# A kernel of cross attention and a routed FFN: the order of small routing products on TensorE and of routing steps on VectorE, and one weight split moved to an earlier step

**Profiler page.** The page is one execution under the profiler, slowest core; times in us unless marked ns, Lnnn a source line. Parts: engine busy times, 40 slices in busy tenths (PEclk is TensorE's granted clock), DMA queues, the critical chain, the costliest instruction groups (busy, mean ns, idle before and its releaser), DMA issues.

```text
span 154.8 us, 2762 instructions
## 1 busy us (share of the span) xinstructions
PE 119.8 (77%) x737; PEld 101.0 (65%) x737; DVE 111.9 (72%) x319; ACT 95.0 (61%) x261; POOL 86.1 (56%) x119
## 2 busy tenths in 40 slices
PE   0266024996995899889999999988999999887710
PEld 0124012874884678666687899978999999875500
DVE  1977899869956949967898899994656555413694
ACT  3343972961758769787875667774667776665000
POOL 6799604208367776287757778885455555561000
PEclk9999999999998579999999999999999999999996
DMA  5899999999999992452134347443433210002963
GB/s 176 271 386 387 319 331 320 254 404 397 403 395 397 403 349 84 132 62 56 48 91 128 103 135 168 137 114 105 121 91 76 79 48 5 0 0 67 373 244 132
DMA packets 21359, 30.14 MB, mean 195 GB/s; under 512 B 7288, under 2 KB 15676, under 8 KB 21216
## 3 DMA queue, kind: packets, MB, share of 16 engines
q1 hardware_dynamic: 17328, 24.68, 47.3%
q0 software_dynamic: 4016, 5.29, 12.5%
HBM read 20.43 MB, written 13.33 MB: 218 GB/s over the span
## 4 chain that ended last, share of the span: by engine, by line
PE 52%; DVE 23%; issue 7%; POOL 6%; DMA 5%; ACT 4%; DVEq 0%; POOLq 0%; SPq 0%; ACTq 0%
PE bank L1001 14%; PE bank L872 8%; PE bank L990 4%; PE bank L1014 4%; PE bank L979 4%; DVE x L689 4%; PE bank L885 4%; DVE r L560 2%; DMA lo_raw<-y_pairs 2%; PE bank L1032 2%; PE bank L1028 2%; PE bank L1031 2%; PE bank L1029 2%; PE bank L1030 2%; PE bank L857 2%
## 5 line engine op out<-in xcount | busy, mean ns | idle before, releaser
L326 POOL DMA_INDIRECT y_pairs<-mx,ints x31 | 35.0, 1128 | 21.7 <-ACT mx L503 12.5
L872 PE MATMUL bank<-r,sw 128*128 128x256 f32 (+1 forms) x96 | 26.8, 433 | 2.7 <-DVE h_plain L604 2.7
L1001 PE MATMUL bank<-w_hi,xT 128*128 (+1 forms) x92 | 24.0, 342 | 1.1 <-DVE w_lo L590 1.1
L872 PEld LDWEIGHTS bank<-r,sw 128*128 128x128 f32 (+1 forms) x96 | 19.3, 209 | 7.7 <-DVE h_plain L604 3.9
L308 POOL DMA_INDIRECT x_slots<-r x16 | 16.3, 1020 | 9.7 <-issue 5.0
L488 ACT ACTIVATE q_ctx<-bank 128x176 f32<-128x176 f32 x31 | 9.8, 317 | 15.3 <-PE bank L1001 12.4
L320 POOL DMA_INDIRECT x_slots<-r,ints x14 | 14.7, 1047 | 7.0 <-issue 3.7
L779 DVE TENSOR_TENSOR q_ctx<-q_ctx,bank 128x176 f32<-128x176 f32 x31 | 10.4, 337 | 10.4 <-ACT q_ctx L488 9.7
L392 ACT ACTIVATE r<-x,small 128x256 f32<-128x256 f32 x16 | 8.7, 593 | 14.3 <-POOL small L300 14.3
L1001 PEld LDWEIGHTS bank<-w_hi,xT 128*128 128x128 f32 x92 | 14.9, 189 | 1.5 <-issue 1.3
L1001 PE MATMUL bank<-w_lo,xT 128*128 (+1 forms) x46 | 14.8, 322 | 0.0
(11 more groups left out here) (139 smaller groups left out, 306.6 us busy)
## 6 DMA issues: line engine op xcount, KB each, us to landing
lo_raw<-weights_dram SPq DMA_DIRECT2D x16, 480.0 KB, 11.9
x_slots<-lo_raw SPq DMA_DIRECT2D x1, 4144.0 KB, 23.3
xg<-x_slots SPq DMA_DIRECT2D x31, 128.0 KB
hi_raw<-weights_dram SPq DMA_DIRECT2D x16, 128.0 KB, 12.1
lo_raw<-y_pairs SPq DMA_DIRECT2D x4, 512.0 KB, 5.0
sw<-shared_dram SPq DMA_DIRECT2D x1, 1088.0 KB, 8.7
x<-x_dram SPq DMA_DIRECT2D x4, 256.0 KB, 2.9
r<-context_dram SPq DMA_DIRECT2D x2, 512.0 KB, 6.6
```

The lines of the kernel that those rows point to most:

```text
L326: pool.indirect_dma_start(y_dram, bass.IndirectOffsetOnAxis(ap=dest_of[:, j:j + 1], axis=0), yo[:, j % YSLOT, :], None, bounds_check=TOPK ...
L872: last = mm(up_ps[n % 2][0:m, part * S:(part + 1) * S], sw[:, w0:w0 + m], xT_all[:, b, c, :], start=(c == 0), stop=(c == DC - 1))
L1001: last = mm(to, half[:, n % 2, c * P:(c + 1) * P], wt[:, bass.ds(e * row + c * UP, UP)], start=(q == 0), stop=(q == 3 * DC - 1))
```

**Timings so far.**

- time, median of 3 runs: 157.32 us (157.15 to 157.39)
- the profiled execution: time, span: 156.51 us, 154.8 us
- busy: TensorE, VectorE, ScalarE, GpSimd: 77%, 72%, 61%, 56%
- chain that ended last, by engine: TensorE 52%, VectorE 23%, GpSimd 6%, DMA 5%, ScalarE 4%, issue 7%
- TensorE from 48.5 to 51.0 us: idle until `choose(3)` is done
- granted TensorE clock: 1.00 to 49.0 us, 0.50 from 49.5 to 56.0 us, 1.00 from 63.0 us
- `root(7)` on GpSimd starts: 42.88 us
- wait of the slot loads for the 16 indirect writes ends: 62.8 us
- first expert step's product on TensorE: 70.45 us

**Reference program.**

```python
x = x + fp8_quant_dequant(layernorm(x)) @ fp8_quant_dequant(ctx) + mask   # 4 x 256 x 256
t = layernorm(x)
scores = softmax(t @ gate_w.T)                       # 16 experts
weights, indices = top_k(scores, 2)
for e in range(16):
    w_e = sum(where(indices == e, weights, 0))
    y = y + ((silu(t @ w1[e].T) * (t @ w3[e].T)) @ w2[e].T) * w_e
z = (silu(t @ sw1.T) * (t @ sw3.T)) @ sw2.T          # the shared FFN
out = x + y + z
```

**Patch.** Three things are moved. On TensorE `prefix(1)` stands ahead of `attention(3)`, `prefix(2)` ahead of `shared_down(0)`, and `shared_up(4)` stands ahead of `prefix(3)`. On VectorE `round_ctx(3)` goes ahead of `slots(0)`, `shared_mul(0)` ahead of `attend(2)`, `choose(1)` ahead of `round_x(3)`, and `slots(1)` from behind `attended_moments(3)` to a place ahead of `attend(3)`; three low units of the down products change places with `add_z(0)`, `choose(3)` and `slots(3)`. In `LO_AT`, step 5 has two low units in place of one and step 14 none in place of one; the units between them each move up by one place. Nothing is added or taken away.

```diff
-LO_AT = {-1: 1, **{s: 2 - s % 2 for s in range(RAW)}, **{s: 1 for s in range(RAW, E - 1)}}
+LO_AT = {-1: 1, **{s: 2 - s % 2 for s in range(RAW)}, RAW - 3: 2, **{s: 1 for s in range(RAW, E - 2)}}
...
             attended_moments(1)
             choose(0)
             round_x(2)
+            round_ctx(3)
             slots(0)
-            round_ctx(3)
+            shared_mul(0)
             attend(2)
             attended_moments(2)
-            shared_mul(0)
+            choose(1)
             round_x(3)
-            choose(1)
             shared_mul(1)
+            slots(1)
             attend(3)
             attended_moments(3)
             shared_mul(2)
-            slots(1)
             choose(2)
             slots(2)
             shared_mul(3)
-            down_lo(0)
+            down_lo(0, 1)
             add_z(0)
             choose(3)
-            down_lo(1)
+            down_lo(2)
             slots(3)
-            down_lo(2, 3, 4)
+            down_lo(3, 4)
...
             shared_up(1)
             shared_up(2)
+            prefix(1)
             attention(3)
             turn_t(4)
             turn_t(5)
-            prefix(1)
             gate_logits(4)
             gate_logits(5)
             shared_up(3)
+            prefix(2)
             shared_down(0)
             turn_t(6)
             turn_t(7)
-            prefix(2)
             gate_logits(6)
             gate_logits(7)
+            shared_up(4)
             prefix(3)
-            shared_up(4)
             shared_up(5)
```

**Outcome.** The edit cost 0.6% of the run time.

The changed kernel takes 158.39 us (median) where the kernel before takes 157.16 us beside it: a ratio of 1.006, 95% interval 1.0037 to 1.0083. It is slower by about 0.6%. Two of its 20 executions (161.19 and 162.12 us) fell in a slower state; the ratio and the ranges here leave them out, the median of 158.39 us does not (without them it is 158.32 us). The other 18 lie further apart than before: from 156.88 to 158.98 us, against 156.87 to 157.87 us. Five of them, up to 157.46 us, are as fast as the kernel before; 13 lie between 157.89 and 158.98 us.

What follows compares the result with a forecast made beforehand. Routing and its indirect writes set when the expert steps start: 0.8 us later, less 1.1 us from the low unit, plus 0.3 us, nearly nil at 157.3 us; near-even half clock made it 157.9 us, 8 in 10 between 156.2 and 159.9.

Steps and rivals of the forecast that it cites:

- the late start: Start of the expert steps, behind spill_ready: about 0.8 us later, from 1.4 us of shift less 0.6 us.
- the low unit: Expert steps: tile 16 no longer waits for the last one, giving 1.1 us, less 0.3 us around tile 9.
- the half clock: TensorE after some 2 us idle ahead of shared_up(8): 1.7 us for that product, more for shared_down; near an even chance.
- The late layer norm piece: root(7) on GpSimd, started at 42.88 us before: it and all later writes shift by about 1.4 us.
- the 0.6 us: round_ctx(3) ahead of slots(0) on VectorE: slots(0), first writes, root(6) and shared_mul(1) come about 0.6 us later.
- slack of 0.6 us: Between the 16 indirect writes landing at 62.8 us and spill_ready at 63.43 us; absorbs 0.6 us of the writes' delay.
- the sum of the prediction: Whole kernel without half clock: later steps and the low unit's gain sum to nearly nil, 157.3 us.
- The strongest way to the other side: root's delay absorbed as VectorE and TensorE lose waits for the prefixes; low unit gives its whole 1.1 us: 156.2 us.

**Why the prediction was right.**

The prediction was 157.9 us, slower, and the kernel took 158.39 us, 0.6% slower than before. The main cause, outright: the new order on VectorE makes the last piece of the second layer norm on GpSimd (`root(7)`) start 1.5 us later; 13 of the 16 indirect writes stand behind it in that queue, so the step that waits for all of them (`spill_ready`), and with it the expert steps, comes 1.3 us later, and the longer idle time of TensorE is followed by half clock, which costs about 1 us more. With one of the writes moved ahead of that piece, and nothing else changed, the kernel took 156.49 us, 0.5% faster than before. With the slot numbers of batch 1 alone put back behind the last attended sum it took 156.61 us.

The mechanism was forecast. The sizes were not exact, and part of the closeness of the number is luck: the late start and the low unit were both taken too small and the half clock too large. The 157.9 us is also a mean of two outcomes, 157.3 us without half clock and 1.7 us or more above it with it.

- **The late layer norm piece: right, and a little larger than said.** The prediction had it start 1.4 us later; it was 1.53 us, after 0.39 us by which the whole profile was late. Of it 0.83 us are the slot numbers of batch 1 ahead of the last attended sum, forecast at 0.85 us, and 0.70 us the shared product ahead of them (`shared_mul(1)`), forecast at 0.6 us.
- **How the 0.6 us came about: in part luck.** The prediction said that the slot numbers of batch 0, and with them two writes, come 0.6 us later, and that the layer norm piece behind them (`root(6)`) and, by way of ScalarE, `shared_mul(1)` come later by as much. The slot numbers did start 0.57 us later. But the piece had waited 0.27 us for the attended moments after the two writes, which the prediction left out, so it started only 0.29 us later; 0.42 us more came from one of its instructions, which took 1.24 us in place of 0.82 us, for a reason that no run shows. Nor is the 0.6 us a loss of its own: with that move undone as well as that of the slot numbers of batch 1 the kernel took 156.66 us, the same as with the latter alone, because the attended sum of batch 2 then became later, which `root(6)` waits for too.
- **The start of the steps: right in direction, mis-sized.** Less a slack of 0.6 us, the prediction had the steps start 0.8 us later. `spill_ready` was 1.3 us later (1.70 less 0.39): from the start of the piece to that of the last write it took 17.81 us in place of 17.47 us, and `spill_ready` ran 0.12 us after the data had landed, so that 0.5 us of the slack was used. Half clock then made the first step's product later by another 1.16 us.
- **The low unit: right, and a little more than said.** The prediction had tile 16 wait 1.1 us for the last low unit (3.11 us behind tile 15 where the period is 1.99 us), and 0.3 us lost to the extra unit. It compared starts of pieces of unequal length; from end to end tile 16 came 3.36 us behind tile 15, a wait of 1.4 us. Moved alone, the unit made the kernel before faster by 1.0 us (156.16 against 157.15 us); tile 16 waited no more, and the extra unit took back some 0.2 us by tile 10 (21.55 us from the first step's product to that of tile 10, in place of 21.37 us).
- **The clock: right that it comes, too large in its size, and it is what makes the kernel slower.** The prediction held half clock after some 2 us of idle time for near an even chance, at 1.7 us for the shared product behind it and more for the next. The profile has it: 2.43 us idle, then 1.2 GHz from 67 to 70 us. It cost 0.93 us for the first product (2.90 us in place of 1.97 us), whose first part still ran at 2.4 GHz, and 0.22 us for the next. With the idle time filled by six products that nothing reads, the clock stayed at 2.4 GHz and the kernel took 157.31 us, as much as before (157.26 us). So without the clock the late start and the low unit cancel, as the sum of the prediction had it, and the clock adds 1.1 us. That five of 18 executions were as fast as before would fit a clock that does not fall in each of them; with one trace of the kernel that is not shown. The Trainium skill, page "TensorE: Matmul & The Clock Gate", section "What's actually happening", says that the gate sets the array's clock by how busy it has lately been and knows two levels; the trace agrees on the levels, with stretches at 1.00 and at 0.50.
- **The strongest way to the other side did not come.** It was that the delay is absorbed because VectorE and TensorE lose waits for the ranking products. They did lose some (the wait of 2.72 us ahead of the slots of batch 2 became 1.10 us), but neither was last: GpSimd's queue was, and `spill_ready` waited 0.96 us for the last write.

The order on TensorE, the most visible part of the change, is not what made the kernel slower: three kernels that keep it whole took 156.5 to 156.7 us. But all that was measured as a gain over before in them is the low unit; with the unit alone the kernel took 156.16 us. Whether the rest of the new order costs the 0.3 to 0.5 us between them is open, since the intervals overlap; the order on TensorE alone was not run.

**What to carry to other kernels.**

Before a step is moved ahead on one engine, look at what it makes later, and at what stands behind that in an in-order queue on another engine: here 0.83 us of slot numbers ahead of the last attended sum held back a small layer norm piece on GpSimd and, behind it, thirteen writes of about 1.3 us each. Taking a wait away is worth nothing if the same wait comes up again behind it: the 1.01 us ahead of `slots(0)` went, and 1.56 us ahead of `shared_mul(1)` came. If a small step has to wait for a late input, put the queue's ready work ahead of it; that took one moved line and gave back 1.9 us. And a longer wait on TensorE can cost twice, once as the wait and once as half clock for the products behind it.

**What the runs showed of the hardware.**

In the profile of the changed kernel TensorE's clock was still at 1.00 through the 2.43 us of idle time and fell only at about 67 us, when the engine was busy again; in the kernel before it fell within the idle time itself, by 49.5 us, after `gate_logits` had ended at 48.4 us. In the kernel with only the low unit moved, which runs the same program up to there, the clock stayed at 1.00 through the same idle time of 2.58 us and fell at about 52.1 us, when the engine was busy again. After idle times of 1.37 and 1.51 us ahead of `shared_up(8)` it stayed at 1.00 in the profiles of kernels with an earlier `spill_ready`. Half clock also came with no long wait just ahead of it: at about 43.4 us in the changed kernel the clock fell, after waits of only 0.62, 0.15 and 0.36 us since 39.4 us. In three of the six profiles with this order on TensorE that stretch shows half clock (`shared_up(3)` takes 3.42 to 3.62 us), in the other three it does not (1.97 us).

The last indirect write starts at 62.61 us and GpSimd is done with it after 0.97 us, but its data have landed only at 65.01 us, 2.40 us after the start. The Trainium skill, page "Perfetto Trace Analysis", section "DMA Instruction — SWDGE (GPSIMD)", says that the end shown for such an instruction is that of the making of descriptors and not of the moving of data. The trace agrees, by the 1.43 us between the two ends.
